# Columns of queries and keys permuted so that a transfer to the attention operands moves longer runs

**Trace summary.** The page is one execution under the profiler, slowest core; times in us unless marked ns, Lnnn a source line. Parts: engine busy times, 40 slices in busy tenths (PEclk is TensorE's granted clock), DMA queues, the critical chain, the costliest instruction groups (busy, mean ns, idle before and its releaser), DMA issues.

```text
span 964.4 us, 35148 instructions
## 1 busy us (share of the span) xinstructions
PE 811.9 (84%) x11931; PEld 635.0 (66%) x11932; DVE 748.8 (78%) x2085; ACT 629.9 (65%) x1409; POOL 578.3 (60%) x974
## 2 busy tenths in 40 slices
PE   1658899998999999999998999845179999999994
PEld 0446667776767777777776777633168787788884
DVE  1677899999999999999999999744556666666663
ACT  0336788888888888888888888756244444445451
POOL 7875777887787788788788775335502322323232
PEclk9968999999999999999999999886579999999998
DMA  3274556765665765665665665472232222323220
GB/s 82 63 123 103 116 102 142 145 119 133 147 127 125 141 140 121 147 139 124 132 140 113 143 150 129 101 194 91 111 98 82 92 85 77 99 75 97 80 80 6
DMA packets 157315, 108.82 MB, mean 113 GB/s; under 512 B 17652, under 2 KB 146790, under 8 KB 157174
## 3 DMA queue, kind: packets, MB, share of 16 engines
q1 hardware_dynamic: 141554, 79.94, 37.0%
q0 software_dynamic: 9504, 19.68, 7.5%
q10 hardware_dynamic: 6116, 7.36, 2.7%
HBM read 59.91 MB, written 47.20 MB: 111 GB/s over the span
## 4 chain that ended last, share of the span: by engine, by line
PE 47%; DVE 17%; issue 11%; DMA 8%; ACT 6%; POOL 6%; SPq 3%; ACTq 0%; DVEq 0%; POOLq 0%
PE s_bank L863 6%; PE t_bank L863 6%; PE misc L722 6%; DMA Qs_all<-nmT 6%; PE o_bank L875 6%; PE misc L875 6%; DVE nm L1191 5%; PE misc L678 3%; DVE qkl L1317 3%; PE o_bank L825 3%; PE misc L686 3%; PE s_bank L785 3%; PE misc L738 2%; PE t_bank L798 2%; DVE bst L1156 1%
## 5 line engine op out<-in xcount | busy, mean ns | idle before, releaser
L945 ACT ACTIVATE probs<-t_bank 128x512 f32<-128x512 f32 x384 | 227.8, 597 | 95.9 <-PE t_bank L798 90.9
L1191 DVE TENSOR_REDUCE nm<-s_bank 128x4 f16<-128x512 f32 x384 | 253.4, 677 | 30.4 <-PE s_bank L785 29.6
L632 POOL DMA_INDIRECT out_dram<-xn,tokens x70 | 72.8, 1041 | 187.3 <-DVE xn L1438 176.0
L722 PE MATMUL misc<-xT,wqkv 128*128 128x256 f16 x960 | 128.6, 284 | 22.0 <-DVE o L1292 15.5
L722 PEld LDWEIGHTS misc<-xT,wqkv 128*128 128x128 f16 x960 | 92.0, 101 | 45.4 <-DVE o L1292 18.1
L567 POOL DMA_INDIRECT routed<-row,slot_i x64 | 64.0, 1000 | 65.4 <-DVE slot_i L1310 53.1
L785 PE MATMUL s_bank<-Ks_all,Qs_all 48*128 48x128 f16 x1536 | 78.2, 222 | 20.7 <-DVE nm L1191 20.6
L798 PE MATMUL t_bank<-Qs_all,Ks_all 49*128 49x128 f16 x1536 | 76.8, 220 | 17.8 <-DMA Qs_all<-nmT 13.4
L1420 DVE CAST Qs_all<-probs 128x512 f16<-128x512 f32 x105 | 47.1, 449 | 49.2 <-ACT probs L1059 49.2
L886 ACT ACTIVATE xT<-misc 128x768 f16<-128x768 f16 x50 | 41.9, 838 | 66.4 <-PE misc L678 66.4
L785 PEld LDWEIGHTS s_bank<-Ks_all,Qs_all 48*128 48x128 f16 x1536 | 44.4, 95 | 54.0 <-DVE nm L1191 34.4
(11 more groups left out here) (188 smaller groups left out, 1994.2 us busy)
## 6 DMA issues: line engine op xcount, KB each, us to landing
Qs_all<-qk_dram SPq DMA_DIRECT2D x192, 96.0 KB
Ks_all<-qk_dram SPq DMA_DIRECT2D x192, 96.0 KB
row<-routed SPq DMA_DIRECT2D x35, 400.0 KB, 3.2
qk_dram<-qkh SPq DMA_DIRECT2D x32, 256.0 KB
qk_dram<-qkl SPq DMA_DIRECT2D x32, 256.0 KB
qk_dram<-qkh SPq DMA_DIRECT2D x32, 128.0 KB, 1.9
qk_dram<-qkl SPq DMA_DIRECT2D x32, 128.0 KB, 2.2
hb<-in_L_ffn_W_dram ACTq DMA_DIRECT2D x1, 2304.0 KB, 22.2
```

Source lines behind the costliest of these rows:

```text
L632: pool.indirect_dma_start(out=out.rearrange("b s d -> (b s) d"), out_offset=bass.IndirectOffsetOnAxis(ap=tokens[:, c, j:j + 1], axis=0), i ...
L722: mm = pe.matmul(m[:, half * GT:half * GT + GT], wqkv[:, r, part, t * P:t * P + P], xT[:, k, :], start=i == 0, stop=i == len(TERMS) - 1)
L945: nc.scalar.activation(probs[k % PROBS][:, :], t_bank[k % 2][:, :], ACT.Exp, scale=SCALE)\
L1191: V.tensor_reduce(nm[at.par(off)][:, b, k % 2, 4 * (cc // 2):4 * (cc // 2) + 4], s_bank[k % 2][:, :].rearrange("n (i m) -> n i m", i=4), A ...
```

**Timings so far.**

| what | value |
|---|---|
| median time of 3 runs | 967.27 us (964.12 to 969.87) |
| profiled execution: its own time, its span | 966.11 us, 964.4 us |
| TensorE matmul (PE) busy | 811.9 us, 84% of the span |
| VectorE (DVE) busy | 748.8 us, 78% |
| ScalarE (ACT) busy | 629.9 us, 65% |
| GpSimd (POOL) busy | 578.3 us, 60% |
| moved by DMA | 108.82 MB in 157,315 packets |
| packets under 512 B, under 2 KB, under 8 KB | 17,652, 146,790, 157,174 |
| first and last start of a first score product (`s_bank`) | 54.6 us, 633.4 us |
| issues of the stacks, `Qs` and `Ks` | 192 and 192, 96 KB each |

**Task.**

```python
h = _L0_tok_ref(...)                      # (64, 128, 192) embedding and layer norm
h = h + _L0_attn_ref(_layernorm(h), ...)
h = h + _L0_ffn_ref(_layernorm(h), ...)   # each token through the expert with the largest gate

def _L0_attn_ref(x, W_qkv1, W_qkv2, W_proj, ...):
    q1, k1, v1 = _qkv(x, W_qkv1)
    q2, k2, v2 = _qkv(x, W_qkv2)
    attn1 = softmax(einsum('bhnd,bhmd->bhnm', q1, k1) * scale)
    attn2 = softmax(einsum('bhnd,bhmd->bhnm', q2, k2) * scale)
    diff_attn = attn1 - lam * attn2
    out = einsum('bhnm,bhmd->bhnd', diff_attn, v1)
    ...                                   # rms norm, then
    return out @ W_proj + b_proj
```

**Patch.** Columns of the query and key weights are put in another order: before, a tile of 128 columns held one group of heads after another, each as 16 consecutive columns; now the four heads of a group are innermost, so that for each of the 16 numbers of a head the rows of four heads lie side by side in the scratch. The scratch is shaped by side (queries, keys), partition and 3 x 256 tokens, so that a write has one run of 1.5 KB for each partition, and a stack row is one run of 4 x 1.5 KB. The first write holds the three tiles of the queries and the second the three tiles of the keys (before: four tiles and two). Each side of the stacks is moved by four transfers, two of 32 rows and two of 16 rows, instead of six of 16 rows. The place of a head in the stacks changes with it (`head_of`), and the maxima are written three apart.

```diff
@@ -150,7 +150,7 @@
 def head_of(k, i, depth):
 
     a, b = k % 2, k // CH
-    return slice(64 * a, 64 * a + depth), 4 * (k % CH // 2) + i, slice(b * P, b * P + P)
+    return slice(64 * a, 64 * a + depth), 3 * i + k % CH // 2, slice(b * P, b * P + P)
 
 
 def chunk_of(slot, lag):
@@ -306,7 +306,7 @@
         u_bank, y_bank = s_bank + t_bank, [o_bank, misc[2]]
 
 
-        qk_dram = nc.dram_tensor("qk_dram", [3, 2, QK, GT], F16, kind="Internal").ap()
+        qk_dram = nc.dram_tensor("qk_dram", [3, 2, 2, P, 3 * GT], F16, kind="Internal").ap()
         routed = nc.dram_tensor("routed", [ROWS, ROW], F32, kind="Internal").ap()
 
         names = ("x_in_done emb_in consts_in w_in wqkv_set ones_set pads_set setup_pool ids_t ids_x ids_done "
@@ -350,11 +350,11 @@
 
         def by_fours(cols, a):
 
-            return cols.rearrange("p (q a i d) -> p q a i d", a=2, i=4, d=HD)[:, :, a]
+            return cols.rearrange("p (q a i d) -> p q a d i", a=2, i=4, d=HD)[:, :, a]
 
         def by_pairs(cols, a):
 
-            return cols.rearrange("p (q i a d) -> p q i a d", a=2, i=4, d=HD)[:, :, :, a]
+            return cols.rearrange("p (q a d i) -> p q a d i", a=2, i=4, d=HD)[:, :, a]
 
         block = ctx.enter_context(nc.Block())
 
@@ -387,38 +387,35 @@
                     c = at.par(1)
                     apart(sp, S["qkh_set"], v_qk1)
                     apart(sp, S["qkl_set"], v_qk1)
-                    to_dram(c, 0, 4, S["scr_w1"])
+                    to_dram(c, 0, S["scr_w1"])
                     apart(sp, S["qkh_set"], v_qk)
                     apart(sp, S["qkl_set"], v_qk)
-                    to_dram(c, 4, 6, S["scr_w2"])
+                    to_dram(c, 1, S["scr_w2"])
 
                     apart(sp, S["t_ready"], v_t)
                     if at.it is None and at.const + 1 < 3:
                         sp.wait_ge(S["ones_set"], at.const + 2)
 
                     apart(sp, S["scr_w1"], v_scr)
-                    stack(c, 0, (0, 0, 1))
+                    stack(c, 0)
                 neg_max(at, 1, v_nm[1])
                 if at.active(1):
-                    apart(sp, S["scr_w1"], v_scr)
                     apart(sp, S["scr_w2"], v_scr)
-                    stack(c, 1, (0, 1, 0))
-
-            def to_dram(c, t0, t1, done):
+                    stack(c, 1)
+
+            def to_dram(c, side, done):
                 for part, t in ((0, qkh), (1, qkl)):
-                    sp.dma_start(qk_dram[c, part].rearrange("(t p) n -> p t n", p=P)[:, t0:t1], t[:, t0:t1, :])\
+                    sp.dma_start(qk_dram[c, part, side], t[:, 3 * side:3 * side + 3, :].rearrange("p t n -> p (t n)"))\
                         .then_inc(done, 16)
 
-            def stack(c, side, parts):
-
+            def stack(c, side):
+
+                into = (Qs, Ks)[side][c].rearrange("p t n -> p (t n)")
+                both_at, high_at = ((0, 2 * HD), (HD, 0))[side]
                 for a in range(2):
-                    for r, part in enumerate(parts):
-                        rows = slice(64 * a + HD * r, 64 * a + HD * r + HD)
-                        src = qk_dram[c, part, side * 2 * D:(side + 1) * 2 * D].rearrange(
-                            "(p a d) n -> a d p n", a=2, d=HD)[a]
-                        dst = (Qs[c] if side == 0 else Ks[c])[rows, :, :]
-                        sp.dma_start(dst, src)\
-                            .then_inc(ops_in[c], 16)
+                    both = qk_dram[c, :, side].rearrange("h (a d i) m -> a h d (i m)", a=2, d=HD)[a]
+                    sp.dma_start(into[64 * a + both_at:64 * a + both_at + 2 * HD, :], both).then_inc(ops_in[c], 16)
+                    sp.dma_start(into[64 * a + high_at:64 * a + high_at + HD, :], both[0]).then_inc(ops_in[c], 16)
 
             def neg_max(at, b, v_nm):
                 if at.active(-1):
@@ -776,7 +773,7 @@
                     off, k = chunk_of(slot, LAG_S)
                     if at.active(off):
                         if k == 0:
-                            ge(pe, ops_in[at.par(off)], at.turned(off, 12 * 16))
+                            ge(pe, ops_in[at.par(off)], at.turned(off, 8 * 16))
                         ge(pe, S["s_used"], at.val(off, NCH, k))
                         for i in range(4):
                             for a in range(2):
@@ -1188,7 +1185,7 @@
                     ge(dve, S["s_ready"], at.val(off, NCH, k + 1))
                     if k == 0:
                         ge(dve, S["nm_ready"], at.val(off, 2, -4))
-                    V.tensor_reduce(nm[at.par(off)][:, b, k % 2, 4 * (cc // 2):4 * (cc // 2) + 4],
+                    V.tensor_reduce(nm[at.par(off)][:, b, k % 2].rearrange("n (i q) -> n i q", q=3)[:, :, cc // 2],
                                     s_bank[k % 2][:, :].rearrange("n (i m) -> n i m", i=4),
                                     AX.X, ALU.max, negate=True).then_inc(S["s_used"], 1)
```

**Outcome.** The edit cost 18.9% of the run time.

The changed kernel takes 1148.38 us (median of 4 runs, 1146.9 to 1148.74); beside it the kernel before took 966.31 us. The ratio is 1.1887 with an interval of 1.1845 to 1.1928: 182 us slower, where 961 us had been forecast.

What follows compares the result with a forecast made beforehand. The prediction took compute engines, VectorE busiest, to bound the attention stage, with DMA latency felt only at the maxima. From 967.3 us it took 6.5 us, half the wait counted, giving about 961 us, between 950 and 970 us.

Steps and rivals of the forecast that it cites:

- The step that failed: Attention-stage stack transfers: 12 x 192 runs of 512 bytes become 192 rows of 6 KB, same bytes, cutting the queue's time.
- the landing of the maxima: Negated maxima behind the query stack in the same queue: landing should fall from 4.1 to about 2.5 us.
- the compute engines bind the stage: Attention stage, 150 to 600 us: VectorE busy 428.8 of 450 us, TensorE 415.8; DMA latency felt at one point.
- the 6.5 us that the forecast had kept: TensorE's idle before the second score product: at most 13.4 us to gain, half counted because other waits take some back.
- Some 116,000 packets: Queue of the stacks and writes: some 116,000 of its 141,554 packets, about 40 ns each, were to go.
- A third to a half of the queue's time: Estimated saving in the queue, whose packets held 16 engines for 37.0% of the span, from fewer packets.
- The named way to a slower time: VectorE's strided maximum write costing some 30 ns, 384 times: 11.5 us, less 6.5 gives 972 us; 0.12 for slower.

**Why the prediction was wrong.**

**The main cause, which the prediction did not have.** The change joins two stack transfers of 16 rows into one of 32 rows, whose source begins with a dimension of two (high part, low part). Such a transfer ran on 2 of the 16 DMA engines: its 4-byte end packets number two, its 6 KB packets run two at a time, 236 to 247 ns each, 16 rows one after another on each engine. Each step also moves the negated row maxima of its two blocks of tokens, through the same queue. Those of the second block are spread over twelve engines, two of which are that pair, and stand behind the queries' rows there. They landed 7.9 us after their issue in the period that was followed, against 4.1 us (means 8.0 and 3.6 us), and the second score product waited 136.4 us for them in all, against 13.4 us. With the joined transfers cut in two and all else of the change kept, the kernel took 960.54 us instead of 1148.38 us, and that wait was 6.7 us: the whole loss of 182 us comes from the joining.

**The same, by a page.** The Trainium skill, "DMA: Bandwidth & Descriptors", section "Why a DMA increments its semaphore by 16 and not by 1", says that the number of engines is the largest up to 16 that divides the size of the slowest dimension, other than 1, of both sides; here these are 2 and 32, which gives 2. The traces agree: two end packets for each joined transfer, sixteen for each transfer of 16 rows.

**The step that failed.** The prediction took the step from 2,304 runs of 512 bytes to 192 rows of 6 KB for less work on sixteen engines, and had the landing of the maxima fall from 4.1 to about 2.5 us. It priced bytes and packets as an average over the engines, by the queue's share of 16 engines' time, and did not ask how many engines a transfer's outer dimension can be dealt to. That share did fall, from 37.0% of 964.4 us to 21.0% of 1147.0 us, while the landing went from 4.1 to 7.9 us: the path ran over two engines, and the average counts the fourteen others with them.

**Which queue place costs.** The loss hangs on the queries' side, whose stack is issued 4.4 us ahead of the maxima that the next product needs. With the queries' transfers cut and the keys' left joined, the kernel took 964.54 us; the other way round it took 1194.4 us. The keys' rows occupy two engines just as long, but the first block's maxima, which stand behind them, have more room: in the kernel with only the queries' transfers cut they are issued 6.2 us after the first of the keys' transfers and land 4.8 us after that, just ahead of the product that needs them.

**Waiting and clock.** The span grew by 182.6 us, of which 116.1 us is more idle time of TensorE and 66.5 us is more busy time for the same 11,931 matmuls. The stretches of the changed kernel show how the second follows from the first (us, then busy time of TensorE matmul and weight load, VectorE, ScalarE, GpSimd; granted clock, DMA share, GB/s):

```profile
309.00:315.00 6.00, 1.80 (x26) 1.12 (x18) 4.04 (x14) 1.77 (x6) 5.24 (x13) 0.85 0.23 75
315.00:319.00 4.00, 3.94 (x47) 2.32 (x49) 0.98 (x4) 2.75 (x7) 1.57 (x3) 0.50 0.14 56
319.00:323.00 4.00, 4.00 (x29) 3.10 (x26) 2.70 (x8) 2.32 (x5) 1.53 (x2) 0.50 0.43 139
323.00:331.00 8.00, 7.89 (x146) 6.40 (x145) 6.72 (x22) 7.08 (x15) 3.68 (x6) 0.98 0.29 93
```

In the first 6 us TensorE was busy for 1.80 us; they hold one wait for the maxima, of 4.25 us:

```profile
315.06 0.61 PE L795 MATMUL t_bank<-Qs_all,Ks_all 49*128 49x128 f16 x8 [4.25 <-DMA Qs_all<-nmT]
```

Their mean granted clock was 0.85. For the next 8 us it was 0.50, the lower of the two levels (1.2 GHz), and 0.98 from there. Before the change it was 1.00 from 150 to 600 us; in the changed kernel the mean of that same stretch is 0.86:

```profile
150.00:600.00 450.00, 360.88 (x5545) 270.75 (x5545) 325.81 (x998) 295.22 (x677) 277.78 (x485) 0.86 0.30 102
```

The wait is paid a second time in slower matmuls: one of the second score product took 242 ns on average instead of 220. That the clock accounts for all of the 66.5 us was not measured by itself.

**What was right, and where it was luck.** The prediction had it that the compute engines bind the stage and that longer runs gain little. With the joined transfers cut in two, the kernel took 960.54 us, 0.9939 of the time before (0.9914 to 0.9965), beside the 961 us of the forecast, and the maxima landed after 2.4 us on average, where about 2.5 us had been expected. But that is another kernel than the one forecast, and the agreement of the times is in part luck. The wait for the maxima fell by 6.7 us (13.4 to 6.7), near the 6.5 us that the forecast had kept after giving half of the wait back to others. What stayed was mainly something else: 8.1 of the 13.4 us lay after 600 us, where the stage runs out, 7.1 of them in a single wait, and in the cut kernel such a wait of 6.4 us is still there. Other waits did take some back: the first score product waited 24.1 us for VectorE instead of 20.6. And of the 7.7 us between the two profiled spans, 5.8 us are less busy time of TensorE (811.9 to 806.1, at a mean granted clock of 0.955 instead of 0.948) and only 1.9 us less idle time.

**What was mis-sized.** Some 116,000 packets were to go. The prediction's own runs for each step, 2,304 to 192 and 1,536 to 512, give 100,352 in 32 steps; 104,192 went, the 3,840 end packets with them. Its 0.76 us for the issue of the two small transfers is that of one of them; the two took 1.54 us. Its landing of 4.1 us was one period of many, with a mean of 3.6 us.

A third to a half of the queue's time was to go; with sixteen engines at work it went from 37.0% of 964.4 us (357 us) to 31.7% of 956.7 us (303 us), 15%. Longer runs were faster for each byte, but only a little. A packet of 6,144 bytes took 444 ns on average there, 13.8 bytes a nanosecond on each engine. The packets of 512 bytes before took 37.8 ns on average, stacks and writes together; writes that stand apart in the trace took 27.0 ns (23 groups of 1,024 packets), which leaves an estimated 45 ns for those of the stacks, 11.4 bytes a nanosecond. The writes went from 27.0 ns for 512 bytes to 66 ns for 1.5 KB, 19 to 23 bytes a nanosecond.

**The named way to a slower time** was the strided write of the maxima, at 30 ns each. The mean time rose by 7 ns (677 to 684 ns), the busy time by 1.3 us in all. The loss came from the other part of the diff, the one that was taken for the gain.

**What to carry to other kernels.**

Before transfers are joined, look at the outermost dimension of both sides: a joined transfer whose source begins with a dimension of two can end on two engines, as here with rows of 6 KB. In a profile, count the small end packets against the number of transfers, and read a low share of the DMA engines together with the landings: here a low share with a long landing meant few engines, not spare bandwidth. What stood behind the joined transfer in the queue paid for it, so a small transfer that a compute engine waits for is the one to look at.

**What the runs showed of the hardware that was not expected.**

A transfer of the maxima whose packets were spread over twelve engines was done on ten of them within 0.3 us; its other two packets came 6 us later, and the product that needed it started only behind them. Packets of 6 KB took 238 ns (median over the run) in the changed kernel, where mostly two engines moved them, and 399 ns with all stack transfers on sixteen engines. In one step of the kernel with only the keys' side cut they took 730 to 810 ns while two engines still had queries' rows and the others moved keys' rows. And a wait of 4.25 us on TensorE, in 6 us in which it was busy for 1.80 us, was followed by 8 us at the granted clock of 0.50.
